# A GRU recurrence: the state kept as two stacked terms, and its input gates taken into PSUM step by step

## The diff under test

The input products and gelus of all 17 chunks run ahead of the recurrence into one tile `hg`. In each step two matmuls with `wih` write the input gates of the next step into PSUM: two gates into one bank, the third beside the recurrent product of another. The state enters TensorE as `zn`, 128 partitions: z*h on the lower half and (z-1)*n on the upper; `whh` holds W_hh twice, negated in the upper half. The subtraction that makes `hs` stays, for the output and for the next z*h, and `nb` is computed a second time for it. The gates are sigmoids with their bias in the activation; r and n lie on the upper partitions. `wih` has 64 columns of zeros so that the third gate falls on the upper half. Seven more small loads stand at the head of the tail.

```diff
...
@@ -652,26 +650,26 @@
         yl = [sb(f"yl{k}", [128, TILES, 128]) for k in range(2)]
         sq = [sb(f"sq{k}", [128, GROUP]) for k in range(2)]
         sd = [sb(f"sd{k}", [128, GROUP]) for k in range(2)]
-        hg = [sb(f"hg{b}", [128, GN]) for b in range(2)]
-
-        grz = [sb(f"grz{k}", [128, GS, SEQS]) for k in range(2)]
-        gn = [sb(f"gn{k}", [HALF, GS, SEQS]) for k in range(2)]
-        cn = sb("cn", [HALF, SEQS])
+
+        hg = sb("hg", [128, GC * GS * SEQS])
         hs = [sb(f"hs{k}", [HALF, GS, SEQS]) for k in range(2)]
         hx = sb("hx", [128, GS, PAIRS])
         eps = sb("eps", [128, 1])
         hcp = [sb(f"hcp{k}", [128, GROUP]) for k in range(2)]
-        rt = sb("rt", [HALF, SEQS])
+
+        rt = sb("rt", [128, SEQS])
+        un = sb("un", [128, SEQS])
         zt = sb("gzt", [HALF, SEQS])
         nt = sb("nt", [HALF, SEQS])
         nb = sb("nb", [HALF, SEQS])
-        za = sb("gza", [HALF, SEQS])
+
+        zn = sb("zn", [128, SEQS])
         w1t = sb("w1t", [128, 2, 128])
         b1 = sb("gb1", [128, 1])
-        wih = sb("wih", [128, 192])
-        whh = sb("whh", [HALF, 192])
+        wih = sb("wih", [128, 256])
+        whh = sb("whh", [128, 192])
         brz = sb("brz", [128, 2])
-        bn = sb("bn", [HALF, 2])
+        bn = sb("bn", [128, 2])
         ident = sb("tident", [128, 128])
         ones = sb("ones64", [128, 128])
         dsk = sb("tdsk", [128, 3])
...
@@ -752,14 +750,18 @@
                 sp.dma_start(dst, src).then_inc(S["t_c"], 16)
             for b in range(2):
                 h = slice(64 * b, 64 * b + 64)
-                load(brz[h, 0:1], io["bih"][b])
-                load(brz[h, 1:2], io["bhh"][b])
+                load(brz[h, 0:1], io["bih"][1 - b])
+                load(brz[h, 1:2], io["bhh"][1 - b])
+                load(whh[h, 0:64], io["WhhT"][:, 64:128])
+                load(whh[h, 64:128], io["WhhT"][:, 0:64])
+                load(whh[h, 128:192], io["WhhT"][:, 128:192])
                 load(dsk[h, :], io["Dt"])
-            load(bn[:, 0:1], io["bih"][2])
-            load(bn[:, 1:2], io["bhh"][2])
-            load(whh[:], io["WhhT"])
+            load(bn[HALF:128, 0:1], io["bih"][2])
+            load(bn[HALF:128, 1:2], io["bhh"][2])
             load(b1[:], io["b1"])
-            load(wih[:], io["WihT"])
+            load(wih[:, 0:64], io["WihT"][:, 64:128])
+            load(wih[:, 64:128], io["WihT"][:, 0:64])
+            load(wih[:, 192:256], io["WihT"][:, 128:192])
             load(ident[:], io["ident"])
             load(ones[:], io["ones64"])
             load(eb1[:], io["eb1"])
...
@@ -810,6 +812,7 @@
             nc.gpsimd.memset(ew1[:], 0.0).then_inc(S["t_z"], 1)
             nc.gpsimd.memset(hT[:, CHUNKS[2] * COLS:TOK], 0.0).then_inc(S["t_z"], 1)
             nc.gpsimd.memset(eps[:], EPS).then_inc(S["t_z"], 1)
+            nc.gpsimd.memset(wih[:, 128:192], 0.0).then_inc(S["t_z"], 1)
             def add_state(i, k, i0):
 
                 pool.wait_ge(S["t_hc"], i * 2 + 2)
...
@@ -826,20 +829,17 @@
         @block.vector
         def _(dve):
             dve.wait_ge(S["t_c"], NC_)
-            dve.wait_ge(S["t_z"], 6)
-
-            nc.vector.tensor_scalar(whh[:, 0:128], whh[:, 0:128], 0.5, None, ALU.mult).then_inc(S["t_w"], 1)
-            nc.vector.tensor_scalar(whh[:, 128:192], whh[:, 128:192], 0.25, None, ALU.mult).then_inc(S["t_w"], 1)
+            dve.wait_ge(S["t_z"], 7)
+
+            nc.vector.tensor_scalar(whh[HALF:128, :], whh[HALF:128, :], -1.0, None, ALU.mult).then_inc(S["t_w"], 1)
             nc.vector.tensor_tensor(brz[:, 0:1], brz[:, 0:1], brz[:, 1:2], ALU.add).then_inc(S["t_w"], 1)
-            nc.vector.tensor_scalar(bn[:, 1:2], bn[:, 1:2], 0.5, None, ALU.mult).then_inc(S["t_w"], 1)
+            nc.vector.memset(zn[:], 0.0).then_inc(S["t_w"], 1)
             for v in range(3):
                 nc.vector.tensor_copy(eb2p[:, v, :], eb2[:]).then_inc(S["t_b3"], 1)
                 if v < 2:
                     dve.wait_ge(S["t_b3"], 2 * v + 1)
                     nc.vector.tensor_tensor(eb2[:], eb2[:], eb2p[:, v, :], ALU.subtract).then_inc(S["t_b3"], 1)
                     dve.wait_ge(S["t_b3"], 2 * v + 2)
-            dve.wait_ge(S["t_w"], 4)
-            nc.vector.tensor_copy(cn[:], bn[:, 1:2].broadcast_to([HALF, SEQS])).then_inc(S["t_w"], 1)
             nc.vector.memset(hs[1][:, GS - 1, :], 0.0).then_inc(S["t_w"], 1)
 
             def skip(i, k, i0):
...
@@ -879,25 +879,28 @@
             def gru(i, k, i0):
                 for s in range(GS):
                     m = i * GS + s
-                    n_ps = bank[6 + (s + k) % 2][0:HALF, 0:SEQS]
+                    n_ps = bank[6 + (s + k) % 2][HALF:128, 0:SEQS]
+                    n_in = bank[6 + (s + k) % 2][HALF:128, SEQS:2 * SEQS]
                     before = hs[k][:, s - 1, :] if s else hs[1 - k][:, GS - 1, :]
                     dve.wait_ge(S["t_rz"], m + 1)
                     dve.wait_ge(S["t_pn"], m + 1)
-                    nc.vector.scalar_tensor_tensor(nt[:], rt[:], 1.0, n_ps, ALU.add, ALU.mult).then_inc(S["t_rh"], 1)
+                    nc.vector.scalar_tensor_tensor(un[HALF:128], n_ps, bn[HALF:128, 1:2], rt[HALF:128], ALU.add, ALU.mult).then_inc(S["t_rh"], 1)
                     dve.wait_ge(S["t_rh"], m + 1)
-                    nc.vector.tensor_tensor(nt[:], nt[:], gn[k][:, s, :], ALU.add).then_inc(S["t_rn"], 1)
+                    nc.vector.scalar_tensor_tensor(un[HALF:128], n_in, bn[HALF:128, 0:1], un[HALF:128], ALU.add, ALU.add).then_inc(S["t_rn"], 1)
                     wait(dve, "t_hs", m, i0 * GS + s)
 
                     dve.wait_ge(S["t_gz"], m + 1)
-                    nc.vector.scalar_tensor_tensor(za[:], zt[:], 1.0, before, ALU.add, ALU.mult).then_inc(S["t_q"], 1)
+                    nc.vector.tensor_tensor(zn[0:HALF], zt[:], before, ALU.mult).then_inc(S["t_q"], 1)
                     dve.wait_ge(S["t_nt"], m + 1)
-                    nc.vector.scalar_tensor_tensor(nb[:], zt[:], 1.0, nt[:], ALU.subtract, ALU.mult).then_inc(S["t_nb"], 1)
-                    dve.wait_ge(S["t_nb"], m + 1)
+                    nc.vector.scalar_tensor_tensor(zn[HALF:128], zt[:], 1.0, nt[:], ALU.subtract, ALU.mult).then_inc(S["t_nb"], 1)
+
+                    nc.vector.scalar_tensor_tensor(nb[:], zt[:], 1.0, nt[:], ALU.subtract, ALU.mult).then_inc(S["t_n2"], 1)
+                    dve.wait_ge(S["t_n2"], m + 1)
                     dve.wait_ge(S["t_q"], m + 1)
                     if s == 0:
 
                         wait(dve, "t_hc", (i - 1) * 2, (i0 - 1) * 2)
-                    nc.vector.scalar_tensor_tensor(hs[k][:, s, :], za[:], 0.5, nb[:], ALU.mult, ALU.subtract).then_inc(S["t_hs"], 1)
+                    nc.vector.tensor_tensor(hs[k][:, s, :], zn[0:HALF], nb[:], ALU.subtract).then_inc(S["t_hs"], 1)
 
             run2(dve, GC, gru)
             dve.wait_ge(S["t_h4"], GC)
...
@@ -994,37 +997,26 @@
 
             act.wait_ge(S["t_c"], NC_)
             norm("t")
-            act.wait_ge(S["t_w"], 6)
-
-            def gates(i, k, i0, piece):
-
-                if piece < 2:
-                    act.wait_ge(S["t_h1"], i * 2 + (piece + 1))
-                    wait(act, "t_gxm", i * 4, i0 * 4)
-                    nc.scalar.activation(hg[piece][:], bank[piece][:, 0:GN], ACT.Gelu, bias=b1[:, 0:1]).then_inc(S["t_gel"], 1)
-                else:
-                    act.wait_ge(S["t_gxm"], i * 4 + (piece - 1))
-                    wait(act, "t_rn", (i - 1) * GS, (i0 - 1) * GS)
-                    b = piece % 2
-                    rows, out, bias = (128, grz[k], brz) if piece < 4 else (HALF, gn[k], bn)
-                    nc.scalar.activation(out[:, :, PAIRS * b:PAIRS * b + PAIRS], bank[4 + b][0:rows, 0:GN].rearrange("p (s n) -> p s n", s=GS),
-                                         ACT.Identity, bias=bias[:, 0:1]).then_inc(S["t_gx"], 1)
-
-            for piece in range(PIECES):
-                gates(0, 0, 0, piece)
-
-            def gru(i, k, i0, more=True):
+            act.wait_ge(S["t_w"], 4)
+
+            def gelu(i, k, i0):
+                for b in range(2):
+                    act.wait_ge(S["t_h1"], i * 2 + (b + 1))
+                    at = bass.ds(i * (GS * SEQS), GS * SEQS)
+                    nc.scalar.activation(hg[:, at].rearrange("p (s b n) -> p s b n", s=GS, b=2)[:, :, b, :],
+                                         bank[2 * k + b][:, 0:GN].rearrange("p (s n) -> p s n", s=GS), ACT.Gelu, bias=b1[:, 0:1]).then_inc(S["t_gel"], 1)
+            run2(act, GC, gelu)
+
+            def gru(i, k, i0):
                 for s in range(GS):
                     m = i * GS + s
                     g_ps = bank[2 + (s + k) % 2]
                     act.wait_ge(S["t_pg"], m + 1)
-                    nc.scalar.activation(rt[:], g_ps[0:HALF, 0:SEQS], ACT.Tanh, scale=0.5).then_inc(S["t_rz"], 1)
-                    wait(act, "t_nb", m, i0 * GS + s)
```

(86 more changed lines are left out.)

## What the kernel has to compute

```python
h = jax.nn.gelu(jnp.einsum('btd,id->bti', x, W1) + b1, approximate=False)
gx = jnp.einsum('bti,gi->btg', h, W_ih) + b_ih

def step(hprev, g):
    gh = hprev @ W_hh.T + b_hh
    xr, xz, xn = jnp.split(g, 3, axis=-1)
    hr, hz, hn = jnp.split(gh, 3, axis=-1)
    r = jax.nn.sigmoid(xr + hr)
    z = jax.nn.sigmoid(xz + hz)
    n = jnp.tanh(xn + r * hn)
    hnew = (1.0 - z) * n + z * hprev
    return (hnew, hnew)
```

## Where the time went without the edit

| | before |
|---|---|
| median of 3 runs | 7481.47 us |
| profiled execution, its own time | 7476.97 us |
| span of its trace | 7475.2 us |
| busy share PE, DVE, ACT, POOL | 79%, 78%, 64%, 83% |
| first product with the gate (L886) of the recurrence starts | 6584.4 us |
| last one starts | 7141.8 us |
| table load ahead of the first gelu (L1004) | 1.28 us |

### One profiled run, no edit

The page is one execution under the profiler, slowest core; times in us unless marked ns, Lnnn a source line. Parts: engine busy times, 40 slices in busy tenths (PEclk is TensorE's granted clock), DMA queues, the critical chain, the costliest instruction groups (busy, mean ns, idle before and its releaser), DMA issues. The chain is left out here.

```text
span 7475.2 us, 168062 instructions
## 1 busy us (share of the span) xinstructions
PE 5906.9 (79%) x49521; PEld 3507.4 (47%) x49521; DVE 5816.2 (78%) x7479; ACT 4772.8 (64%) x11257; POOL 6177.2 (83%) x2676
## 2 busy tenths in 40 slices
PE   5777787787777787788777777777878777589979
PEld 3444444444444444444444444444444444356645
DVE  5888888888888888888888888888888888643368
ACT  5767676676776776777666666666767677333322
POOL 6999999999999999999999999999999999500000
PEclk9999999999999999999989899998999899855569
DMA  3222222222222222222333333333333333200000
GB/s 91 56 55 55 55 54 55 56 55 54 54 55 55 55 56 54 55 54 55 76 65 66 64 65 66 66 66 66 68 78 67 66 67 68 61 2 0 0 2 16
DMA packets 1410997, 406.15 MB, mean 54 GB/s; under 512 B 1219953, under 2 KB 1346116, under 8 KB 1409365
## 3 DMA queue, kind: packets, MB, share of 16 engines
q1 hardware_dynamic: 1410133, 395.07, 23.4%
HBM read 273.33 MB, written 121.48 MB: 53 GB/s over the span
## 5 line engine op out<-in xcount | busy, mean ns | idle before, releaser
L341 POOL TENSOR_TENSOR h<-h 128x1024 f32<-128x1024 f32 x2624 | 6123.8, 2379 | 263.8 <-DVE h L398 225.8
L511 ACT ACTIVATE h<-psD 128x480 f32<-128x480 f32 (+1 forms) x6312 | 3481.8, 592 | 1511.7 <-PE psD L602 1428.2
L398 DVE TENSOR_TENSOR h<-h,psX 128x1024 f32<-128x1024 f32 x2630 | 3199.5, 1220 | 1047.5 <-POOL h L341 682.1
L602 PE MATMUL psD<-row,al 128*128 128x160 bf16 x16832 | 2007.2, 242 | 747.4 <-ACT h L511 606.3
L602 PEld LDWEIGHTS psD<-row,al 128*128 128x128 bf16 x16832 | 1324.4, 101 | 1388.4 <-ACT h L511 1095.1
L614 PE MATMUL psC<-h,cz 128*32 128x320 f32 x16832 | 1653.2, 467 | 7.4 <-DVE h L398 4.0
L394 DVE TENSOR_TENSOR psX<-psX,bt 128x1024 f32<-128x1024 f32 x1315 | 1610.3, 1225 | 18.8 <-PE psX L544 17.7
L544 PE MATMUL psX<-rdx,sel 128*128 128x256 bf16 x5260 | 869.8, 289 | 557.3 <-DVE h L398 417.6
L544 PEld LDWEIGHTS psX<-rdx,sel 128*128 128x128 bf16 x5260 | 417.2, 99 | 1241.2 <-issue 739.4
L541 PE MATMUL psX<-ua,ub 128*128 128x256 bf16 x5260 | 877.8, 291 | 49.7 <-DVE h L398 35.9
L541 PEld LDWEIGHTS psX<-ua,ub 128*128 128x128 bf16 x5260 | 599.5, 151 | 503.0 <-DVE h L398 236.9
(11 more groups left out here) (135 smaller groups left out, 4434.1 us busy)
## 6 DMA issues: line engine op xcount, KB each, us to landing
ub<-ubd SPq DMA_DIRECT2D x526, 90.0 KB
ua<-uad SPq DMA_DIRECT2D x2104, 22.5 KB
row<-ud SPq DMA_DIRECT2D x263, 157.5 KB
row<-ud SPq DMA_DIRECT2D x263, 135.0 KB
ud<-d SPq DMA_DIRECT2D x526, 60.0 KB, 1.9
y<-ysb SPq DMA_DIRECT2D x1315, 16.0 KB, 2.5
yld<-y SPq DMA_DIRECT2D x450, 40.0 KB
row<-ud SPq DMA_DIRECT2D x263, 67.5 KB
```

Of the source, the lines that this page charges most:

```text
L341: nc.gpsimd.tensor_tensor(now, now, before, ALU.mult).then_inc(S["s_u"], 1)
L398: nc.vector.tensor_tensor(now, now, new, ALU.add).then_inc(S["s_h"], 1)
L511: nc.scalar.activation(hb[ke][:, :, :, :, e0:e0 + ne].rearrange("p a t x e -> p (a t x) e"), psD[i % 2][:, 0:ne * COLS].rearrange("p (e c) ...
L602: last = nc.tensor.matmul(psD[i % 2][:, v * COLS:(v + 1) * COLS], al[:, 16 * q + j + v, :], row[k][:, j + v, :], start=True, stop=True)
```

## Forecast, written ahead of the run

It took the tail's recurrence as bound by the chain and TensorE's queue by turns, tying at 2.27 us a step after the change. 136 us off, 26 us and 2 us on gave 108 us less: 7374 us, range 7340 to 7412 us.

## On the chip

Run time went down by 1.2%.

The kernel after takes 7396.99 us (median of 4 runs, 7387.87 to 7408.91) against 7482.31 us before: 85.3 us less, a ratio of 0.9882 with a 95% interval of 0.987 to 0.9894. It lies inside the range; the forecast gain was 108 us.

What follows compares the result with a forecast made beforehand.

Steps and rivals of the forecast that it cites:

- the forecast gain: Whole kernel: 136 us off, 26 us on for the stage ahead, 2 us for loads and a table load: 108 us less.
- The two bounds by turns: Tail recurrence before: the chain bounds steps that carry nothing else, TensorE's queue the 6 of 11 with an input piece.
- the mean of 3.00 us: Tail recurrence before: 557.4 us for 186 intervals, the step time from which the forecast gain was counted.
- The step of 2.27 us: Recurrence after: TensorE's four matmuls, 3 x 0.62 + 0.41 = 2.27 us a step, for 136 us off over 186 intervals.
- a chain of 2.25 us: Recurrence after: the chain ends at 2.20 us and restarts TensorE near 2.25 us, tying with its matmuls.
- a chain longer by 0.1 us: Recurrence after: a named risk that would make the gain 19 us smaller.
- The stage ahead: Before the recurrence: 34 input matmuls without a gap, 35 us, some 9 us already in the kernel before; 26 us on.
- the loads: Seven more loads, counted together with a table load at 2 us on.
- half the clock in part of the stage: Stage ahead: input matmuls of 0.86 us each, 29 us, would take about twice that at half clock; 35 us taken.
- The clock: Recurrence: granted clock kept at 0.50 as before; if it rises in the loop, the gain is larger.
- The risk on the other side: Recurrence: two table loads a step if sigmoid and tanh share no table, some 480 us more; slower overall had chance 0.04.

## Afterwards

### Why the prediction came out right in direction and range, and 23 us off in size

**The main cause.** The time came from taking the input products of the next chunk out from between the steps. Before, they held the recurrent matmuls back in 7 of 11 steps: in 6 they stood ahead of them in TensorE's queue, and in one TensorE waited for ScalarE to copy the last of them out of PSUM, so that a step took 3.00 us on the mean, where an undisturbed one took 2.50 us. When these products, with ScalarE's gelus and copies of them, were left out of the kernel before, it took 7392.4 us in place of 7488.0 us and a step 2.51 us: as much as the whole change, which took 7397.0 us in place of 7482.3 us and 2.49 us a step. The change still makes input gates in every step, but in time in which TensorE would be idle: it ends its four matmuls after 2.11 us and waits 0.37 us for the state.

**The two bounds by turns**, TensorE's queue in 6 of 11 steps and the chain in the others, were read rightly, but a third was missed: one of the others, the last of each chunk, was set by the wait for ScalarE's copy and took 3.74 us, which is 16 x 1.24 = 20 us of the recurrence. The forecast took the mean of 3.00 us from the trace and so had this time in it without knowing. The kernel before with only the stacked state (two terms summed by TensorE, no subtraction ahead of it) kept 3.22 us in a step that carries an input product, while an undisturbed step fell to 2.35 us; together it gained 17.5 us (ratio 0.9979, 0.9968 to 0.999). A shorter chain pays little while another queue sets the step.

**The step of 2.27 us is the term that failed.** The prediction let TensorE's four matmuls (2.27 us) tie with a chain of 2.25 us, and counted 136 us for 186 intervals. Measured were 2.49 us and 94.9 us. It had named a chain longer by 0.1 us as a risk of 19 us; the step came out 0.22 us longer and 41 us dearer. Two things were carried over unchanged from the kernel before, and neither held:

- The two VectorE products ahead of the tanh got a per-partition bias as operand. They take 291 ns; with an immediate in its place they took 227 ns and the step 2.35 us. That is 0.13 us a step and 25 us in all.
- TensorE waits for both halves of the state, on two semaphores. In a step at 6823 us it starts 0.15 us after the end of the later half; with the subtraction put back and one semaphore to wait for, it started after 0.05 us. With the first wait handed to VectorE it also started after 0.05 us, but VectorE's own start then came 0.08 us later and the step stayed at 2.50 us. So some 0.08 to 0.10 us on the path belongs to a second wait, wherever it is put. The Trainium skill, in Perfetto Trace Analysis, Identifying Dependency Chains, says that extra wait instructions may be put ahead of an instruction that waits on several engines. The traces show such an instruction, though both waits here are for VectorE: one of 51 ns a step on TensorE's queue in the kernel after, and in its place one of 21 ns on VectorE's when the wait was handed over.

TensorE wasn't the bound: its four matmuls follow each other at 0.59, 0.41 and 0.48 us, where the forecast took 0.62 us for the wide ones, end after 2.11 us and not 2.27 us, and leave it idle.

**The stage ahead was overrated, and the loads underrated.** The prediction took 35 us for the input products of all chunks, 26 us net of some 9 us that the kernel before spent there already (10.6 us in the trace). They took 22.2 us for 34 products, 0.65 us each in an unbroken row, where a single one took 0.86 us from its start to its end. The forecast had allowed for half the clock in part of the stage; the granted clock was 0.92 from 6566 to 6590 us. The net cost up to the first step was 13.8 us. The seven more loads cost 4.2 us and not 2 us: TensorE's idle time ahead of the tail grew from 35.7 to 39.95 us, and was 39.8 to 40.0 us in three more runs with these loads.

**How the terms add up.** The step gave 41 us less than forecast, the stage ahead cost 12 us less, the loads 2 us more. That the time fell inside the range is in part luck: with the step alone missed, the sum would have been near 7374 + 41 = 7415 us, above the range's end of 7412 us. The traces give 77 us to the change and the medians 85 us; the rest lies within what the scan varies from run to run (its last matmul ended at 6458 to 6478 us in the seven profiles).

**The clock** stayed at 0.50 in the recurrence as forecast; only the first steps after the wide products, up to 6594 us, ran at 0.98.

**The risk on the other side** (a table load for every change between sigmoid and tanh, near 7850 us) did not come: ScalarE's rows have one load of 1.28 us ahead of the first sigmoid and none in the 187 steps. The Trainium skill, in ScalarE: Activation LUTs, Table sets: the hidden batching unit, lists tanh in the set of sigmoid; the trace agrees.

**What the stacked state is worth.** Put back to a single state, with the subtraction on the path, the kernel after took 2.66 us a step and 7426.2 us in one run. So the stacked state gives 0.17 us of the subtraction's 0.25 us, the rest going into the second wait, and the 0.13 us of the biases takes most of that back. That is why the step came out level with the 2.51 us of a step that only lost its input products.

### What to carry to other kernels

In a recurrence read each engine's queue step by step before shortening the chain: if work for later steps stands ahead of the critical matmuls, move it into a stage of its own or into idle time, as a shorter chain alone gives little (17.5 us here). Look at the last step before the prepared data is used, too: the copy that makes it ready can be late. In steps of 2 to 3 us count every operand and wait: a per-partition bias in place of an immediate and a second semaphore on the path cost 0.06 to 0.10 us each time, and they ate what a removed operation gave. When the second wait was moved to another engine of the same chain, its cost moved along.

### What was not expected of the hardware

- A VectorE operation on 64x64 elements in 32 bits, with one input in PSUM, takes 291 ns with a per-partition scalar and 227 ns with an immediate, the rest being equal.
- A second wait delayed TensorE's start by 0.10 us and VectorE's by 0.08 us, though the other write had ended before: 0.29 us before on TensorE in a step at 6823 us, but only 0.03 us before on VectorE.
- ScalarE's sigmoid with a bias per partition takes 310 ns, where the tanh of a PSUM tile without one took 217 ns. The Trainium skill, in ScalarE: Activation LUTs, What ACT_TABLE_LOAD costs, gives about 93 ns for such an operand; the difference here is 93 ns too, but the function changed with the operand, and no run here shows the operand alone. In 185 of 187 steps it stood off the path, since the product behind it waited for the second recurrent matmul.
- Seven more small loads ahead of the tail moved its start by 4.2 us, some 0.6 us each, as they follow each other in one queue.
